# Dense half of a rounded attention rearranged, ternary weights made in its loop, narrow blocks joined, identity products added to TensorE's program

### What does this kernel compute?

```python
# L0 feed-forward: gated experts (silu), dense over tokens
# L1 attention ("rounded"): every linear layer has ternary weights and rounded inputs
def bitnet_linear(x, W, b):
    w_scale = max(mean(abs(W)), 1e-05)
    qW = sign(W) * (abs(W) > 0.5 * w_scale)
    i_scale = max(max(abs(x)), 1e-08) / 127.0        # one maximum over the whole tensor
    qx = clip(round(x / i_scale), -128.0, 127.0)
    return einsum('...i,oi->...o', qx, qW) * (w_scale * i_scale) + b
# two attentions per token against image keys give "fused"; then the dense half:
#   x = x + bitnet_linear(relu(bitnet_linear(concat(fused, average), W_f1, b_f1)), W_f2, b_f2)
# L1 feed-forward: x = x + gelu(norm(x) @ T(W1) + b1) @ T(W2) + b2, with T(w) ternary:
def T(w):
    scale = max(mean(abs(w)), 1e-08)
    return clip(round(w / scale), -1, 1)
# L2 attention: 16 heads of 8 features, over a context; L2 feed-forward: a latent attention with
# 16 heads and a causal mask (the "narrow" attentions), then 8 gated experts with a router
```

### What does the change do?

In the dense half the two maxima over partitions no longer come from GpSimd: TensorE transposes the column of peaks, VectorE reduces the row, and a product with ones spreads the result. Units of the first product are two quads wide, GpSimd shifts six of the eight quads, and for quads 4, 5 and 6 ScalarE scales the second product and GpSimd adds it to x. The bias of the second product is added by GpSimd in the loop block. The ternary weights of the next feed-forward are made in that loop too, and the blocks of each narrow attention are joined into one. `keep_busy` issues products of the identity with itself into an unused bank at eight places.

```diff
+    def keep_busy(self, pe, bank, n):
+        for _ in range(n):
+            pe.matmul(bank[:, 0:P], self.ident[:, :], self.ident[:, :], start=True, stop=True)
@@ ffn0, ffn1, experts2: PE, each quad of the norm
             for n in range(QUADS):
                 tr.tensor(pe, n)
+                k.keep_busy(pe, k.banks[:, 4, :], 2)
@@ Experts.tensor, unit(v, g, e, par)
+            if self.gated and isinstance(v, int) and v == 0:
+                self.k.keep_busy(pe, self.k.r6, 26)
             pe.wait_ge(self.hidden_ready, v + 1)
+class Dense:
...
+    def vector(self, dve, link, v):
+        k, tn = self.k, self.tn
+        if v == 2:
+            dve.wait_ge(k.load_odd, self.loaded)
+            tn.sums_vector(dve, link)
+        if v == 4:
+            tn.scales_vector(dve, link, self.scales)
+        if v in (5, 6):
+            tn.low_vector(dve, link, v - 5, v - 4)
+        if v in (7, 8):
+            tn.made_vector(dve, v - 7, v - 6)
+    def tensor(self, pe, v):
+        if v == 3:
+            self.tn.tensor(pe)
+        if v in (9, 11):
+            i = (v - 9) // 2
+            pe.wait_ge(self.tn.made, i + 1)
+            after(pe, self.copied, i)
+            for c in range(4):
+                last = pe.transpose(self.bank[:, c * P:(c + 1) * P], self.weights[i][:, c * P:(c + 1) * P],
+                                    self.k.ident[:, :])
+            last.then_inc(self.turned, 1)
+    def scalar(self, act, v):
+        if v in (9, 11):
+            i = (v - 9) // 2
+            act.wait_ge(self.turned, i + 1)
+            out = self.up[:, 0, :] if i == 0 else self.down[:, 0, :, :].rearrange("p c n -> p (c n)")
+            act.copy(out, self.bank[:, :]).then_inc(self.copied, 1)
@@ ffn1: PE, ACT and DVE no longer make the weights
-            tn.tensor(pe)
...
-            act.copy(up[:, 0, :], k.ps[0][:, 0, :]).then_inc(copied, 1)
...
-            tn.vector(dve, link, scales)
@@ attention1, loop block: dense.tensor, dense.scalar, dense.vector at the end of each unit; POOL:
+                    pool.wait_ge(prob_ready, 2 * v + 2)
+                    add_bias(pool, k, bias, 2 * v, 2).then_inc(biased, 1)
+                    pool.wait_ge(biased, v + 1)
@@ attention1, dense block, PE
+                def fold(name, nth):
+                    i = rn.INPUTS.index(name)
+                    pe.wait_ge(rn.peaks_ready, nth)
+                    pe.transpose(k.r7[0:1, 0:P], rn.peak[:, i:i + 1], k.ident[:, :]).then_inc(folded, 1)
+                    pe.wait_ge(greatest_ready, nth)
+                    pe.matmul(k.r7[:, P:P + 2], k.ones[0:1, :], greatest[:, :], start=True, stop=True).then_inc(
+                        rn.top_ready, 1)
...
+                for m in range(QUADS // 2):
+                    for c in range(4):
+                        s = 4 * m + c
+                        after(pe, hidden_ready, s - 2)
+                        for i in range(2):
...
+                            out, cols = k.ps[s % 3][:, i, :], slice(c * P, (c + 1) * P)
@@ attention1, dense block, ACT
+                        act.activation(hidden[:, c, pair(m)], k.ps[(4 * m + c) % 3].rearrange("p a n -> p (a n)"),
+                                       ACT.Relu, bias=w["b_f1"][:, c:c + 1],
+                                       scale=rn.out_scale[:, s:s + 1]).then_inc(hidden_ready, 1)
...
+                for i, m in enumerate(LENT):
+                    act.wait_ge(down_done, m + 1)
+                    after(act, added, i - 1)
+                    act.activation(scaled[i % 2].rearrange("p a d -> p (a d)"), k.ps[2][:, m % 2, :],
+                                   ACT.Copy, scale=rn.out_scale[:, t:t + 1]).then_inc(scaled_ready, 1)
@@ attention1, dense block, DVE
+                def take_greatest(nth):
+                    dve.wait_ge(folded, nth)
+                    for i in range(2):
+                        last = dve.tensor_reduce(greatest[:, i:i + 1], k.r7[0:1, 0:P], AX.X, ALU.max)
+                    last.then_inc(greatest_ready, 1)
...
-                for n in range(QUADS):
-                    rn.shift_vector(dve, "cat", rn.tmp[n % 2][:, :], fused[:, quad(n)])
+                for n in range(2):
+                    rn.shift_vector(dve, "cat", rn.tmp[n][:, :], fused[:, quad(n)])
...
+                        last = rn.peak_vector(dve, "h", 4 * m + c, hidden[:, c, pair(m)])
@@ attention1, dense block, POOL
+                for n in range(2, QUADS):
+                    if n >= 4:
+                        pool.wait_ge(cat_rounded, n - 1)
+                    pool.tensor_scalar(lent_cat[n % 2], fused[:, quad(n)], rn.inverse[:, i:i + 1], ROUND,
+                                       ALU.mult, ALU.add).then_inc(lent_shifted, 1)
+                for i, m in enumerate(LENT):
+                    pool.wait_ge(scaled_ready, i + 1)
+                    xq = k.x[:, 4 * m:4 * m + 4, :]
+                    pool.tensor_tensor(xq, xq, scaled[i % 2], ALU.add).then_inc(added, 1)
@@ narrow_attention becomes NarrowLoop; attention2 and latent_attention call its four programs in their own block
         for u in range(self.AHEAD):
             scores(u)
+            self.k.keep_busy(pe, self.W, 8 - 2 * u)
@@ latent_attention, PE, while the first two transposed weights are copied
+                k.keep_busy(pe, k.banks[:, 2, :], 8)
@@ attention2 and latent_attention, POOL (PE, ACT and DVE alike)
+                pool.wait_ge(nw.masks_in, 32)
+                pool.wait_ge(k_ready, QUADS)
+                loop.gpsimd(pool)
@@ experts2, PE, ahead of the norm
+            k.keep_busy(pe, k.banks[:, 4, :], 10)
```

More of the change, by code:

```diff
@@ L1714, in load_ffn1, with __init__, begin, ffn1 @@
         k.load(sp, "odd", b2, d["L1_ffn_b2"].partition_broadcast(P))
-def ffn1(k, load_next):
+class Dense:
+    def __init__(self, k):
+        self.k = k
+        self.up = k.odd[:, 2048:2048 + F1].rearrange("p (a n) -> p a n", a=1)
+        self.down = k.odd[:, 2560:2560 + 4 * D].rearrange("p (a c n) -> p a c n", a=1, c=4)
+    def begin(self, ctx):
+        k = self.k
+        w1, w2, _, _ = ffn1_weights(k)
+        self.weights = (w1.rearrange("p c n -> p (c n)"), w2)
+        self.scales = ctx.enter_context(k.nc.sbuf_tensor("l1f_scales", [P, 2], F32))
+        self.tn = Ternary(k, ctx, "l1f", 1e-8, self.weights)
+        self.bank = k.ps[2][:, 1, :]
+        self.turned = Signals.new(k.nc, "l1f_weights_turned")
+        self.copied = Signals.new(k.nc, "l1f_weights_ready")
+    def vector(self, dve, link, v):
[26 more added lines that the diff above has]
+            act.copy(out, self.bank[:, :]).then_inc(self.copied, 1)
+def ffn1(k, load_next, dense):
     nc = k.nc
@@ L1726, in ffn1 @@
         tr = Turned(k, ctx, "l1f")
[L1727 to L1733, removed]
+        _, _, b1, b2 = ffn1_weights(k)
         biased = sem("biased")
-        ex = Experts(k, ctx, "l1f", tr.xnT, 1, up, down, False, bias1=b1, biased=biased)
+        ex = Experts(k, ctx, "l1f", tr.xnT, 1, dense.up, dense.down, False, bias1=b1, biased=biased)
         loaded = k.loads["odd"]
@@ L1751, in _ @@
         def _(pe):
-            tn.tensor(pe)
[L1753 to L1758, removed]
             for n in range(QUADS):
                 tr.tensor(pe, n)
+                k.keep_busy(pe, k.banks[:, 4, :], 2)
             pe.wait_ge(tr.ready, QUADS)
-            pe.wait_ge(copied, 2)
             ex.tensor(pe)
@@ L2177, in vector, with attention1 @@
                 self.round_ready["img"], 1)
-def attention1(k, load_next, im):
+def attention1(k, load_next, im, dense):
     nc = k.nc
@@ L2189, in attention1 @@
         rounded_average = keep("rounded_average", [P, BATCH], BF16)
+        bias = k.spare[:, 5120:5120 + D]
         fused = keep("fused", [D, TOK])
@@ L2198, in attention1 @@
             tr = Turned(k, ctx, "l1x", xnT=fused)
+            dense.begin(ctx)
+            bias_done, bias_ready, biased = sem("bias_done"), sem("bias_ready"), sem("biased")
             rn.begin("l1x", ("x",))
@@ L2225, in _ @@
                 load_next(sp)
+            dense.loaded = k.loads["odd"]
             @block.tensor
@@ L2299, in _ @@
                     weigh(v)
+                    dense.tensor(pe, v)
             @block.scalar
@@ L2310, in _ @@
                 norm_root_scalar(act, k, tr.norm)
+                act.wait_ge(bias_done, 1)
+                act.copy(bias, k.ps[2][:, 1, 0:D]).then_inc(bias_ready, 1)
                 for n in range(QUADS):
@@ L2350, in _ @@
                         copy_probT(v + 1)
+                    dense.scalar(act, v)
             @block.vector
@@ L2402, in _ @@
                     fuse(v)
+                    dense.vector(dve, link, v)
             @block.gpsimd
@@ L2591, in sb @@
         def sb(name, shape):
-            return ctx.enter_context(nc.sbuf_tensor(f"{tag}_{name}", shape, F32))
+            return ctx.enter_context(k.nc.sbuf_tensor(f"{tag}_{name}", shape, F32))
         def sem(name):
-            return Signals.new(nc, f"{tag}_{name}")
```

(195 more changed lines are left out.)

335 lines of the change are left out of this document (100 added, 235 removed).

### What does the profiler show before the change?

The page is one execution under the profiler, slowest core; times in us unless marked ns, Lnnn a source line. Parts: engine busy times, 40 slices in busy tenths (PEclk is TensorE's granted clock), DMA queues, the critical chain, the costliest instruction groups (busy, mean ns, idle before and its releaser), DMA issues. The chain is left out here.

```text
span 1712.2 us, 48999 instructions
## 1 busy us (share of the span) xinstructions
PE 1528.9 (89%) x19622; PEld 1188.7 (69%) x19622; DVE 1141.2 (67%) x2634; ACT 843.5 (49%) x1556; POOL 428.8 (25%) x474
## 2 busy tenths in 40 slices
PE   6999999979858459989988996999989999999887
PEld 5677778753327148757755774988867787887776
DVE  4556666665777782459976996777746676777543
ACT  5444444445464544347744774222254454545444
POOL 1212222210003211235434441000012214143344
PEclk9999999999959858989988998999999999999899
DMA  9940000010000000010001000000020000000354
GB/s 278 267 108 2 3 2 2 2 26 0 1 14 2 0 8 0 1 42 3 3 6 46 3 4 1 1 0 0 0 64 2 2 2 15 2 15 22 89 151 122
DMA packets 83362, 56.24 MB, mean 33 GB/s; under 512 B 16353, under 2 KB 76100, under 8 KB 83156
## 3 DMA queue, kind: packets, MB, share of 16 engines
q1 hardware_dynamic: 80516, 47.74, 11.6%
q0 software_dynamic: 2272, 4.27, 0.7%
q10 hardware_dynamic: 368, 1.31, 0.2%
HBM read 31.20 MB, written 22.56 MB: 31 GB/s over the span
## 5 line engine op out<-in xcount | busy, mean ns | idle before, releaser
L1543 PE MATMUL bank<-l2f_xnT,odd 128*128 (+1 forms) x512 | 132.6, 382 | 0.6 <-DVEq L3208 0.6
L1255 POOL TENSOR_TENSOR l0x_prob<-l0x_prob,l0x_share 128x1024 f32<-128x1024 f32 x32 | 60.8, 1900 | 282.4 <-DVE l0x_share L1173 282.4
L873 PE MATMUL bank<-ctxT,even 96*128 96x256 f32 x512 | 127.4, 395 | 2.7 <-PEq L49 2.7
L890 PE MATMUL bank<-even,ctxT 96*64 96x512 f32 x512 | 124.5, 607 | 2.1 <-ACT l0x_q L1055 1.9
L1255 POOL TENSOR_TENSOR l3x_prob<-l3x_prob,l3x_share 128x1024 f32<-128x1024 f32 x32 | 60.8, 1900 | 243.9 <-DVE l3x_share L1173 243.9
L1570 ACT ACTIVATE l2f_silu<-bank 128x256 f32<-128x256 f32 x128 | 49.0, 383 | 129.3 <-PE bank L1543 129.3
L873 PEld LDWEIGHTS bank<-ctxT,even 96*128 96x128 f32 x512 | 97.0, 200 | 17.2 <-issue 3.2
L1543 PEld LDWEIGHTS bank<-l2f_xnT,odd 128*128 128x128 f32 x512 | 88.3, 192 | 7.5 <-DVEq L3208 0.8
L1558 PEld LDWEIGHTS bank<-odd,l2f_hidden 128*128 128x128 f32 x512 | 76.0, 193 | 20.2 <-DVE l2f_hidden L1589 12.8
L1558 PE MATMUL bank<-odd,l2f_hidden 128*128 128x128 f32 x512 | 80.4, 281 | 8.6 <-DVE l2f_hidden L1589 8.6
L1169 DVE TENSOR_REDUCE l0x_total<-l0x_prob 128x16 f32<-128x1024 f32 x32 | 39.0, 1220 | 64.7 <-ACT l0x_prob L1064 64.7
(11 more groups left out here) (483 smaller groups left out, 3998.7 us busy)
## 6 DMA issues: line engine op xcount, KB each, us to landing
expert_rows<-blank SPq DMA_DIRECT2D x8, 2178.0 KB, 21.8
l3x_q<-in_L_ffn_W SPq DMA_DIRECT2D x39, 256.0 KB, 2.9
odd<-in_L_ffn_w SPq DMA_DIRECT2D x2, 1408.0 KB, 10.6
l3x_keys<-expert_rows SPq DMA_DIRECT2D x39, 66.0 KB, 2.4
odd<-in_L_ffn_W SPq DMA_DIRECT2D x10, 256.0 KB, 4.2
x<-in_x SPq DMA_DIRECT2D x4, 512.0 KB, 6.7
spare<-in_ctx SPq DMA_DIRECT2D x4, 384.0 KB, 9.2
even<-in_L_xattn_Wo SPq DMA_DIRECT2D x8, 128.0 KB, 5.2
```

The costliest lines, as they stand in the source:

```text
L873: last = pe.matmul(ring[bank][:, e * GT:(e + 1) * GT], wk[:, p * P:(p + 1) * P], k.ctxT[0:C, g * GT:(g + 1) * GT], start=True, stop=True)
L890: last = pe.matmul(ring[b][r * SEQ:(r + 1) * SEQ, :], k.ctxT[0:C, at:at + SEQ], w[:, :, r, :], start=True, stop=True)
L1255: pool.tensor_tensor(a.prob[u % 3][:, :, :], a.prob[u % 3][:, :, :], spread(a.share[u % 2][:, :], SEQ), ALU.mult).then_inc(a.prob_ready, 1)
L1543: last = pe.matmul(out, self.up[:, e, c * P:(c + 1) * P], moving, start=True, stop=True)
```

### What were the times without the change?

| what | value |
|---|---|
| median of 3 runs | 1702.62 us |
| profiled execution, its own time | 1713.97 us |
| its span in the profile | 1712.2 us |
| busy: PE / VectorE / ScalarE / GpSimd | 1528.9 / 1141.2 / 843.5 / 428.8 us |
| granted TensorE clock, mean of the span | 0.936 |
| granted clock from 565 to 578 us, 578 to 598 us | 0.67, 0.90 |
| granted clock from 598 to 622 us, 622 to 638 us | 0.50, 0.50 |
| granted clock from 1060 to 1090 us, 1090 to 1110 us | 0.89, 1.00 |
| L951, a 128x128 f32 product | 278 ns mean |

### What was predicted before the run?

No single engine was taken to bound the kernel: stages wait on chains across engines, TensorE often at its lower clock, VectorE limiting the dense half. Terms 7.6 + 3.3 + 3.5 + 2.5 - 1.5 = 15 us off gave 1688 us, range 1674 to 1699.

### Did it help?

Faster: a run takes 1.1% less time than it did.

The changed kernel took 1684.30 us in the median of four runs (1682.44 to 1691.87) against 1704.21 us before (four runs, 1701.55 to 1706.68): ratio 0.9885, 95% interval 0.9857 to 0.9914, some 20 us. A second measurement beside other runs of the kernel before gave 0.9866 (0.9849 to 0.9882).

The account below looks back on a forecast made before the run.

Parts of the forecast that it names:

- Dense half: Dense half, from its first maximum to its updates of x: 7.6 us off in sum, VectorE being the limit before.
- The first maximum through TensorE: Dense half, VectorE's 5.92 us wait for GpSimd's first maximum: a fold of about 2 us takes 3.5 us off.
- The second cost 1.1 us: Dense half, second maximum, where VectorE waits only 0.55 us: the fold of about 2 us loses 1.4 us.
- Wide units and shifts on GpSimd: Dense half, between the maxima: six of eight shifts leave VectorE, activations get double width; 3.5 us off for both.
- ScalarE as the limit of that stretch: Dense half, between the maxima: ScalarE's sixteen double-width activations become the limit once VectorE loses about 3 us of shifts.
- The three updates taken off VectorE: Dense half, updates of x: three of eight updates of 0.75 us leave VectorE, 2 us off.
- Ternary weights made in the attention loop: Ahead of the feed-forward's norm: 4.8 us go, perhaps 1.5 us come back in the attention loop; 3.3 us in the sum.
- gaps in an engine's busy time would take the new work: Attention loop: gaps of VectorE, PE and GpSimd take weights and bias adds, with perhaps 1.5 us coming back.
- Joined narrow blocks: Heads of both narrow loops: first keys spread without GpSimd's idle time, 2.5 us off, and 1 us in the second block.
- half of the 5.64 us in which GpSimd sat idle: First narrow block: queries still being made keep about half of GpSimd's idle 5.64 us, so 2.5 us come off.
- Identity products: TensorE's stretches at clock 0.50: busy share rises, 2.5 us gained in the feed-forward, 1.5 us lost elsewhere.
- The loss: Identity products delaying real work elsewhere, above all the 26 ahead of the first expert: 1.5 us lost.

### Why was the prediction right, and where its terms were wrong?

The forecast of 1688 us, 15 us faster, was right in direction and nearly in size (1684.30 us, 20 us faster). The main cause of the gain is that identity products in TensorE's waits hold its clock at 2.4 GHz: put alone into the kernel before, they brought 14.5 us (9 to 20), and with them the first 25 us of the first narrow loop ran at a granted clock of 1.00 instead of 0.67. The changed kernel without them took 1697.68 us, a ratio of 0.9925 to before, against 0.9885 and 0.9866 with them. The second cause is the rearranged dense half; with the old one the changed kernel took 1696.24 us instead of 1683.70 us, of which 6.2 to 6.5 us lie in the stages edited. The two add up to more than the whole, so they do not simply add; how far they overlap is within the intervals. Nor do the whole times settle which is the larger; in the stages edited the products bring 9.2 us, alone in the kernel before, and the dense half 6.2 to 6.5 us.

- Dense half, forecast 7.6 us off. Up to the start of its last rounding it measured 7.6 us, 62.5 us against 54.9 us, but 0.7 us is lost again behind it, so it is worth 6.9 us. The first maximum through TensorE saved 4.6 us, not 3.5 us: VectorE had waited 5.92 us for GpSimd and now needs 1.31 us. The second cost 1.1 us, forecast 1.4 us. Wide units and shifts on GpSimd gave 2.9 us, not 3.5 us. The forecast had ScalarE as the limit of that stretch; VectorE stayed the limit and worked without a gap for its last 18.5 us. The three updates taken off VectorE gave 0.5 us, not 2 us, from the second scale to the end of the block (27.35 to 26.86 us): VectorE waits 1.15 us for GpSimd there, and a rounding that began inside a GpSimd add took 2.02 us instead of 1.21 us.
- Ternary weights made in the attention loop, forecast 4.8 us off and 1.5 us back. The 4.8 us went, but the loop grew from 45.8 to 50.9 us. Of these 5.1 us the weights take 3.8 us (with them put back ahead of the norm the loop took 47.1 us) and GpSimd's bias adds the other 1.3 us. The step that failed is that gaps in an engine's busy time would take the new work: VectorE's busy time in the loop rose by 4.4 us with the weights, and the loop by nearly as much. That the loop is a chain across engines, in which work put in a unit lengthens the unit, is the likely reason and was not tried. In the stages it edits this part gains 1.0 us. The whole kernel was 3.2 to 6.5 us faster with it, with intervals that overlap, and where that comes from is open.
- Joined narrow blocks, forecast 3.5 us off. The step that failed is that half of the 5.64 us in which GpSimd sat idle would come off. TensorE waited only 2.11 us for GpSimd's first keys; in the joined block it waits 0.78 us, for the queries, so 1.3 us came off. In the second block its wait went from 2.20 to 2.10 us, since GpSimd is still late there. That is 1.4 us in all. The blocks themselves became 1.3 and 1.6 us shorter, but the second took 53.9 us joined without the products, as before, at a clock of 0.94 both times, and 52.3 us at 1.00. No run took the joins alone out of the changed kernel.
- Identity products, forecast 2.5 us gained in the feed-forward and 1.5 us lost elsewhere. The feed-forward gained 2.3 us, near the forecast. The step that failed is that only this stage was priced: the two narrow loops, whose first 25 us ran at 0.67 and 0.73 before, became 5.2 and 3.2 us shorter. The low clock was in the trace, but the means over the whole loops, 0.91 and 0.94, hide how low their heads were. The loss was about as forecast: the 16 products in the first feed-forward cost 0.4 to 1.8 us, and the 26 ahead of the first expert 0 to 0.9 us, since TensorE waits some 6 us there for VectorE.

The products were priced too low, the ternary weights and the joins too high. These errors are opposite, and that the sum came out within 4 us of the measured time is in part luck.

### What carries over to other kernels?

Look for the granted clock in short stretches, at the head of every loop and after every wait, and price a filler by the stages that run at the half clock behind it; a mean over a long stretch hides them. Fillers are nearly free where TensorE waits anyway: 26 of them cost 0 to 0.9 us in a wait of some 6 us. An engine's idle time in a loop need not hide the work moved into it: 4.8 us taken from a serial stretch came back as 3.8 us in the loop. An idle engine is worth what another waits for it: GpSimd's 5.64 us were 2.11 us to TensorE. An add handed to GpSimd can slow the VectorE instruction beside it, from 1.21 to 2.02 us here.

### What did the runs show of the hardware?

- Waits of 2.49 and 1.86 us at the head of a loop were followed by 20 us at 1.2 GHz (a granted clock of 0.50 from 737 to 757 us in the kernel without identity products), although TensorE was busy for 18.55 us of it. Filled with identity products the same code stayed at 2.4 GHz (1.00 over its first 25.5 us).
- The first maximum over partitions on GpSimd kept VectorE waiting 5.92 us (5.90 us in the changed kernel with the old dense half), the second 0.55 us. Why the first takes longer was not tried.
- A GpSimd add of 128x512 that began while VectorE rounded 128x2048 values took 1.81 and 1.88 us. One that began ahead of the rounding took 1.27 us, and then the rounding took 2.02 us instead of 1.21 us: the one that began second was the slower.
- The first narrow block up to its loop, where the kernels differ only by the join and the loads that moved with it, took 34.0 to 39.0 us in seven kernels, with a mean granted clock between 0.86 and 0.99. The changed kernel, the only one traced twice, gave 35.7 us at 0.93 both times; what sets the slow spell in each kernel no run explains.
